# Spectral attention: gates by tanh in their bank, exponent ahead of gelu, TensorE tap sums in every second step; local attention: router logits by wider products

**Profiler page.** The page is one execution under the profiler, slowest core; times in us unless marked ns, Lnnn a source line. Parts: engine busy times, 40 slices in busy tenths (PEclk is TensorE's granted clock), DMA queues, the critical chain, the costliest instruction groups (busy, mean ns, idle before and its releaser), DMA issues. The chain is left out here.

```text
span 4065.0 us, 117344 instructions
## 1 busy us (share of the span) xinstructions
PE 3666.4 (90%) x45082; PEld 3162.5 (78%) x45082; DVE 2378.9 (59%) x6470; ACT 2074.4 (51%) x6364; POOL 1334.1 (33%) x1919
## 2 busy tenths in 40 slices
PE   8966999588846999699999999999987999999988
PEld 7866999577736999588888888888875677777765
DVE  5555554567765554444444444444437788888885
ACT  3344555344434555234444444343434688888884
POOL 2224655200005565233333333333324122222114
PEclk9987999799978999799999999999998999999999
DMA  3023433411133343300000000000000000000002
GB/s 114 32 96 117 92 90 68 127 33 53 43 110 107 87 95 73 95 3 3 3 3 2 3 3 2 3 3 3 3 11 15 1 2 2 2 2 2 2 2 92
DMA packets 137426, 162.43 MB, mean 40 GB/s; under 512 B 11056, under 2 KB 127696, under 8 KB 136912
## 3 DMA queue, kind: packets, MB, share of 16 engines
q1 hardware_dynamic: 112336, 121.71, 9.3%
q0 software_dynamic: 24576, 33.57, 4.9%
HBM read 96.39 MB, written 58.85 MB: 38 GB/s over the span
## 5 line engine op out<-in xcount | busy, mean ns | idle before, releaser
L2131 ACT ACTIVATE wa_S<-wa_S,wa_top 128x256 f32<-128x256 f32 x1024 | 511.8, 507 | 139.1 <-DVE wa_top L2195 138.2
L1790 DVE TENSOR_TENSOR so_AB<-so_rows,so_masks 128x1024 f32<-128x1024 f32 x256 | 313.6, 1225 | 246.7 <-PE so_rows L1534 227.4
L2195 DVE CUSTOM_DVE_ANT_0 wa_S<-wa_bank,wa_band 128x256 f32<-128x256 f32 x1024 | 366.9, 420 | 8.4 <-issue 8.3
L1849 POOL TENSOR_TENSOR so_state<-so_compact,so_head 128x384 f32<-128x384 f32 x224 | 185.3, 827 | 338.7 <-PE so_bankC L1601 247.6
L2057 PE MATMUL wa_bank<-ident,wa_S 128*128 128x128 f32 x2048 | 274.4, 275 | 22.2 <-ACT wa_probT L2138 22.2
L1779 DVE SCALAR_TENSOR_TENSOR so_compact<-so_compact,so_bankX 128x96 f32<-128x96 f32 x192 | 48.9, 255 | 414.2 <-PE so_bankX L1637 414.2
L2057 PEld LDWEIGHTS wa_bank<-ident,wa_S 128*128 128x128 f32 x2048 | 230.6, 141 | 67.2 <-ACT wa_S L2131 31.2
L1562 PE MATMUL so_bankJ<-so_xnT,so_w 128*128 128x128 f32 x2048 | 253.3, 277 | 1.2 <-ACT so_QT L1699 0.7
L1562 PEld LDWEIGHTS so_bankJ<-so_xnT,so_w 128*128 128x128 f32 x2048 | 242.0, 194 | 1.9 <-ACT so_QT L1699 1.0
L1725 ACT COPY so_OT<-so_bankC 128x128 f32<-128x128 f32 x256 | 68.3, 267 | 307.4 <-PE so_bankC L1601 307.4
L1844 POOL TENSOR_TENSOR so_Ug<-so_U,so_decay_t 128x128 f32<-128x128 f32 x224 | 102.4, 457 | 325.5 <-ACT so_U L1712 325.5
(11 more groups left out here) (421 smaller groups left out, 10016.7 us busy)
## 6 DMA issues: line engine op xcount, KB each, us to landing
m_w_raw<-in_L_ffn_W_dram SPq DMA_DIRECT2D x64, 512.0 KB
sum_dram<-X SPq DMA_DIRECT2D x16, 1024.0 KB, 4.4
X<-sum_dram SPq DMA_DIRECT2D x16, 1024.0 KB, 6.7
X<-in_L_attn_a_x_dram SPq DMA_DIRECT2D x8, 1024.0 KB, 11.6
xn_dram<-m2r_xn SPq DMA_DIRECT2D x16, 512.0 KB, 3.1
sp_gx<-gate_dram SPq DMA_DIRECT2D x64, 128.0 KB, 2.7
xn_dram<-m4r_xn SPq DMA_DIRECT2D x16, 512.0 KB, 3.2
out_dram<-X SPq DMA_DIRECT2D x8, 1024.0 KB, 4.4
```

What stands on the lines that cost most here:

```text
L1790: nc.vector.tensor_tensor(AB[:, t % 2].rearrange("p h m t -> p h (m t)"), rows4[:, :, 0:2 * P], masks[:].rearrange("p m t -> p (m t)")[:, ...
L1849: nc.gpsimd.tensor_tensor(state[:, t % UT], compact[:, t % UT, :, None, :].broadcast_to([P, 3, HG, DK]), head[:, None, :, None].broadcast_ ...
L2131: nc.scalar.activation(S[:, n % 2, z], S[:, n % 2, z], ACT.Exp, bias=top[:, n % 2, z:z + 1], scale=-1.0, accum_out=sums[:, i % 2, SET * c ...
L2195: nc.vector.tensor_tensor_reduce(out=S[:, n % 2, z], in0=bS[g][:, eo * SPAN:(eo + 1) * SPAN], in1=band[:], scale=-(D ** -0.5), scalar=3e38 ...
```

**Old kernel.**

- time, median of 3: 4061.22 us (4061.02 to 4061.59)
- profiled execution: 4066.78 us, span 4065.0 us
- TensorE busy, span: 3666.4 us (90%)
- VectorE, ScalarE, GpSimd busy: 59%, 51%, 33%
- local attention, last copy of the logits: at 272.8 us
- local attention, window 160 to 200 us: TensorE 40.00, VectorE 22.27, ScalarE 13.11, GpSimd 12.56 us of 40
- spectral attention, gates of the first and the last of 8 batches: at 799.8 and 1111.4 us
- spectral attention, window 960 to 1000 us: TensorE 35.09, VectorE 31.26, ScalarE 15.91, GpSimd 4.14 us of 40
- router of the next experts, first normalized tile: at 1186.5 us

**Reference program.**

```
# local attention, per group of 64 tokens
q, k, v = xh @ Wq.T + bq, xh @ Wk.T + bk, xh @ Wv.T + bv
out = softmax(q @ k.T) @ v
# router of the next block
logits = layernorm(x) @ Wg.T

# spectral attention, chunks of 64 tokens, 33 bins, k = 4 low ones
Xh = rfft(chunks, axis=2)
A_low  = block causal attention over the low bins (real and imaginary apart)
y   = depthwise causal conv of the high bins, 7 taps (real and imaginary apart)
H   = gelu(y) @ pw.T
g   = sigmoid(chunks.mean(axis=2) @ gate_w.T)
A_high = H * g + X_high
Y = irfft(concat([alpha * A_low + (1 - alpha) * X_low, A_high]))
```

**Modification.** In the spectral stage:

- `gelus`, `convolve`: in first steps (`u` even) VectorE sums all four pairs; TensorE sums the fourth in second steps alone, in `fb[1]`, behind `v_ready` of the batch being transformed.
- The gate is one `Tanh` from the bank on ScalarE; `close_gates` on VectorE is gone. `sigmoid(z) = (1 + tanh(z/2)) / 2`: the product with the gate becomes `(gx + 1) * H`, and the half goes into the constant `inv_high`.
- On ScalarE `exp_probs` comes before the gelus of the batch and does not follow a gelu of TensorE's sums any more; the `add_normal` of the first two batches goes behind the copies of the weights.

In local attention the logits are no longer computed from the finished tile. `logits = share * (P @ (v Wg)) + xn Wg * std - centre`: eight columns of `Wv.T Wg` and eight of `Wg` stand beside `wv`, so `v` has 273 columns in place of 257 and the weighing 264 in place of 256; GpSimd and VectorE have one small operation more per tile.

```diff
@@ spectral_attention, TensorE
-                def convolve(u):
+                def convolve(b):
                     c, r = ON_PE
-                    if u >= 1:
-                        pe.wait_ge(xT_ready, G * u)
+                    pe.wait_ge(v_ready, min(b + 3, BATCH))
...
-                    room = yb[3][:, 0:2 * G * BINS[r]].rearrange("p (n f) -> p n f", n=2 * G)
+                    room = fb[1][:, 0:2 * G * BINS[r]].rearrange("p (n f) -> p n f", n=2 * G)
...
                     if b >= 1:
                         logits(u - 1)
-                    if b >= 0:
-                        convolve(u)
+                    if b >= 0 and read:
+                        transform(b + 2, 2)
+                        transform(b + 2, 3)
...
@@ ScalarE
-                def copy_gates(b):
+                def bend_gates(b):
...
-                    nc.scalar.copy(zs[:, b % 2], fb[1][0:CB, 0:HID]).then_inc(z_ready, 1)
...
-                    nc.scalar.activation(g[:], zs[:, b % 2], ACT.Exp, scale=-1.0 / CH).then_inc(z_exped, 1)
+                    nc.scalar.activation(g[:], fb[1][0:CB, 0:HID], ACT.Tanh, scale=0.5 / CH).then_inc(g_ready, 1)
...
-                for i in range(2 * TB):
-                    add_normal(i)
...
+                    if b >= 1:
+                        copy_logits(u - 1)
+                    if not attend:
+                        gelu_of_pe(b)
+                        gelus(u + 1)
                     if attend:
                         exp_probs(b + 1)
-                        exp_gates(b + 1)
+                    if b >= 1:
+                        place_logits(u - 1)
...
@@ VectorE
-                def close_gates(b):
-                    dve.wait_ge(z_exped, b + 1)
-                    nc.vector.tensor_scalar(g[:], g[:], 1.0, None, ALU.add).then_inc(g_step, 1)
-                    dve.wait_ge(g_step, b + 1)
-                    nc.vector.reciprocal(g[:], g[:]).then_inc(g_ready, 1)
...
-                        for n, (c, r) in enumerate(ON_DVE):
+                        for n, (c, r) in enumerate(mine):
...
-                        nc.vector.tensor_tensor(H[:, k], yb[k][:, 0:HID], gx[:, s, k], ALU.mult).then_inc(H_ready, 1)
+                        nc.vector.scalar_tensor_tensor(out=H[:, k], in0=gx[:, s, k], scalar=1.0, in1=yb[k][:, 0:HID],
+                                                       op0=ALU.add, op1=ALU.mult).then_inc(H_ready, 1)
@@ local_attention, TensorE
-                        last = nc.tensor.matmul(ps_v[:, 0:HID + 1], xnT[:, i % 4, c], wv[:, c, :], start=(c == 0), stop=(c == HC - 1))
+                        last = nc.tensor.matmul(ps_v[:, 0:WIDE], xnT[:, i % 4, c], wv[:, c, :], start=(c == 0), stop=(c == HC - 1))
...
-                    nc.tensor.matmul(ps_o[:, 0:HID], probT[:, i % 4, :], v[:, i % 4, 0:HID], start=True, stop=True).then_inc(o_done, 1)
-
-                def turn_result(i):
...
-                def logits(i):
...
+                    nc.tensor.matmul(ps_o[:, 0:ROW], probT[:, i % 4, :], v[:, i % 4, 0:ROW], start=True, stop=True).then_inc(o_done, 1)
@@ VectorE, GpSimd
+                    nc.vector.scalar_tensor_tensor(out=R.L[:, i, :], in0=ps_o[:, HID:ROW], scalar=share[:, i % 4:i % 4 + 1],
+                                                   in1=before[:, i, :], op0=ALU.mult, op1=ALU.add).then_inc(L_ready, 1)
...
+                    nc.gpsimd.tensor_scalar(before[:, i], v[:, i % 4, RAW:WIDE], R.var[:, i:i + 1], None, ALU.mult).then_inc(before_ready, 1)
```

More of the change, by code:

```diff
@@ L763, in spectral_attention, with shared, on_dve, sums_to @@
     ON_PE = (HC - 1, 1)
-    ON_DVE = [(c, r) for c in range(HC) for r in range(2) if (c, r) != ON_PE]
-    NDVE = len(ON_DVE)
+    PAIRS = [(c, r) for c in range(HC) for r in range(2)]
+    def shared(u):
+        return u % STEPS == STEPS - 1
+    def on_dve(u):
+        return [at for at in PAIRS if not (shared(u) and at == ON_PE)]
+    def sums_to(u):
+        return sum(len(on_dve(k)) for k in range(u))
     with Stage(nc, "sp") as st:
@@ L825, in spectral_attention @@
         xn_ready, xp_ready, f_done, f_ready = (sem(n) for n in "xn_ready xp_ready f_done f_ready".split())
-        z_done, z_ready, z_exped, g_step, g_ready, g_stored = (sem(n) for n in "z_done z_ready z_exped g_step g_ready g_stored".split())
+        z_done, g_ready, g_stored = (sem(n) for n in "z_done g_ready g_stored".split())
         gx_in = [sem(f"gx_in{s}") for s in range(STEPS)]
@@ L890, in transform @@
                         pe.wait_ge(v_ready, b)
+                    if b >= 3 and n == 1:
+                        pe.wait_ge(gel_pe, b - 2)
                     for j in range(2):
@@ L989, in project_out @@
                     last.then_inc(A_done, 1)
-                def convolve(u):
+                def convolve(b):
                     c, r = ON_PE
-                    if u >= 1:
-                        pe.wait_ge(xT_ready, G * u)
-                    if u == 0:
+                    pe.wait_ge(v_ready, min(b + 3, BATCH))
+                    if b == 0:
                         pe.wait_ge(diag_ready, 1)
-                    room = yb[3][:, 0:2 * G * BINS[r]].rearrange("p (n f) -> p n f", n=2 * G)
+                    room = fb[1][:, 0:2 * G * BINS[r]].rearrange("p (n f) -> p n f", n=2 * G)
                     for tap in range(TAPS - 1, -1, -1):
                         back = TAPS - 1 - tap
-                        last = nc.tensor.matmul(room[:, :, back:], diag[:, tap], spread(u, c, r, back),
+                        last = nc.tensor.matmul(room[:, :, back:], diag[:, tap], spread(STEPS * b + 1, c, r, back),
                                                 start=(back == 0), stop=(tap == 0))
@@ L1064, in _ @@
                         scores(b + 1)
+                    else:
+                        convolve(b)
                     if b >= 1:
@@ L1084, in _ @@
                         inverse(u)
+                    if b == -1:
+                        queries(b + 2)
                     if attend:
                         turn_probs(b + 1)
-                    if read:
+                    if b >= 0 and read:
                         queries(b + 2)
@@ L1096, in _ @@
                         logits(u)
-                        convolve(u + 1)
+                    if b >= 0 and attend:
+                        convolve(b)
+                    if b >= 0:
                         turn_logits(u)
@@ L1172, in gelus @@
                 def gelus(u):
-                    for n, (c, r) in enumerate(ON_DVE):
-                        act.wait_ge(acc_ready, NDVE * u + n + 1)
+                    for n, (c, r) in enumerate(on_dve(u)):
+                        act.wait_ge(acc_ready, sums_to(u) + n + 1)
                         if u >= 2:
@@ L1236, in _ @@
                 act.wait_ge(gel_zeroed, 1)
+                for i in range(2 * TB):
+                    add_normal(i)
                 for b in range(-1, BATCH):
@@ L1252, in _ @@
                             normalize((b + 2) * TB + j)
+                    if b >= 1:
[3 more added lines that the diff above has]
+                        gelus(u + 1)
                     if attend:
                         exp_probs(b + 1)
-                        exp_gates(b + 1)
+                    if b >= 1:
+                        place_logits(u - 1)
                     if read:
-                        copy_gates(b + 2)
+                        bend_gates(b + 2)
+                    if b == -1:
+                        copy_queries(b + 2)
                     if attend:
                         copy_probs(b + 1)
-                    if read:
+                    if b >= 0 and read:
                         copy_queries(b + 2)
@@ L1271, in _ @@
                         copy_logits(u)
-                        gelu_of_pe(u + 1)
+                    if b >= 0 and attend:
+                        gelu_of_pe(b)
                         gelus(u + 1)
+                    if b >= 0:
                         place_logits(u)
@@ L1351, in convolve @@
                             else:
-                                dve.wait_ge(taps, done + NDVE * (back - 1) + n + 1)
+                                dve.wait_ge(taps, done + len(mine) * (back - 1) + n + 1)
                                 ins = nc.vector.scalar_tensor_tensor(out=to, in0=spread(u, c, r, back), scalar=dw[:, c, r, tap:tap + 1],
@@ L1403, in _ @@
                         shift_scores(b + 1)
+                    else:
+                        convolve(u + 1)
                     if b >= 0 and read:
@@ L1408, in _ @@
                         share_scores(b + 1)
-                        close_gates(b + 1)
+                    if b >= 0 and read:
+                        copy_spectrum(b + 2, 2)
+                        copy_spectrum(b + 2, 3)
                     if b >= 0:
-                        if read:
-                            copy_spectrum(b + 2, 2)
-                            copy_spectrum(b + 2, 3)
                         close(u)
@@ L2255, in local_attention @@
     E = 8
```

(64 more changed lines are left out.)

83 lines of the change are left out of this document (40 added, 43 removed).

**After the run.** The kernel now needs 2.1% less time.

The kernel after takes 3974.28 us (median of four runs, 3971.16 to 3985.05), beside 4061.4 us before: a ratio of 0.9785, 95% interval 0.9773 to 0.9797. The profiled execution of after is the slowest of its four, 3985.05 us, so its trace shows some 11 us more than the median.

What follows compares the result with a forecast made beforehand. Local attention was taken as bound by TensorE, the spectral stage by TensorE with a 3.5 us stop per batch ahead of the gates. Two terms of 29 us less made 4061 less 58, 4003 us, range 3976 to 4030 us.

Steps and rivals of the forecast that it cites:

- Term one: Local attention: turn of the result and logits leave TensorE's loop, 0.51 us for each of 64 tiles, 29 us less.
- the size of a turn: Local attention, per tile: 0.58 us saved on TensorE, some 0.07 us given back by wider products, so 0.51 us.
- The preparation: Local attention: small products ahead of the loop and their copies, to cost perhaps 4 us.
- VectorE and GpSimd have room in local attention: Local attention: the small operations added on VectorE and GpSimd fit into their idle time.
- The prediction's way to the other side: Spectral chain 3 us longer per batch, first exponent held up 9 us, local attention gains nothing: about 4094 us; slower 0.04.
- Term two: Spectral stage: seven batches give 27 us, its start and end together some 2 us, 29 us less.
- start and end of the stage: Spectral stage outside the seven batches: some 2 us less together.
- 3.8 us per batch: Spectral stage: TensorE's 3.5 us stop ahead of the gates and 2.3 us of tap sums go, partly overlapping; 3.8 us gained.
- 44.5 us per batch: Spectral stage before the change: the pace of a batch, with TensorE busy most of it.
- VectorE's added tap sums come where it waits for TensorE: Spectral stage: VectorE's six or seven more tap operations, 2.4 us per batch, fall where it waits for TensorE.
- TensorE's tap sums saved are time saved: Spectral stage: TensorE's 2.3 us of first-step tap sums go, counted within the gain of 3.8 us per batch.

**Why the prediction was wrong.**

Faster was right, and the mechanisms of both parts were found in the runs; the sum was not right. 58 us were forecast, in two halves of 29, and 87 were measured (4061.4 to 3974.3 us). Both halves were too small.

**What made the kernel faster.** Two independent things. Local attention gave 37 us in the traces; with the spectral part of the change alone the kernel took 4013.4 us, so 39 us by the medians. The spectral stage gave 47 us, 30 of them in the five full rounds from the third batch to the eighth, which went from 47.1 to 41.2 us. The main cause there is that a chain over three engines became shorter: exponent on ScalarE, sums of the probabilities and reciprocal of the gates on VectorE, copy of the spectrum, gates' product on TensorE, which stood 3.5 us per round at its end. With the exponent behind the logits and the gates on VectorE put back together, the wait of 3.5 us returned and the round took 45.5 us; with TensorE's tap sums of the first step put back as well, 47.2 us, all of the pace of before. Each put back alone changed a round by 0.6 us or less by the means, and by 1.3, 1.0 and 0.4 us in rounds in which the clock did not fall.

**Term one, local attention: 29 us forecast, 36.9 measured. The step that failed is the size of a turn, and a stop that no term had.** The prediction took 0.58 us for the turn of the result and the logits and subtracted 0.07 for wider products, so 0.51 us per tile. The turn shrank from 3.64 to 3.04 us, by 0.60. From the start of the projection of `v` to the start of the weighing it went from 1.45 us (160.48 to 161.93) to 0.92 (161.30 to 162.22), 0.53 us, near the forecast. The rest is in the weighing: from its start to that of the next transpose 0.52 us before and 0.44 after, with eight more columns. Before, its weight load began 0.02 us ahead of it (161.91), behind four products of eight columns; after, 0.23 us ahead (161.99), under the products of `v`. That the short products kept the load from being hidden is read from these starts and was not tried by itself.

The stop is where the variances of the last 32 tiles are computed. TensorE waited there 2.99 us for ScalarE's copy of the turned result, a copy that the change removes, and the granted clock from 125 to 140 us was 0.77; now it waits 1.25 us for the sum of the residual, at full clock. That is 5.0 of the 36.9 us. Over the 63 intervals between the first and the last masked scores the loop took 39 us less, this stop included (29.1 to 261.2 before, 34.6 to 227.7 after). The preparation cost 5.5 us (4 were forecast), and the end, from the last masked scores to the router, was 3.4 us shorter (17.0 to 13.6), which the prediction had left out.

**VectorE and GpSimd have room in local attention: right.** The small operations take 0.23 and 0.31 us, and a plain turn does not wait for them. The prediction's way to the other side, in which the moved additions of the residual hold up the stage's start, did not come either: put back, they made the spectral stage 2.5 us longer.

**Term two, spectral stage: 29 us forecast, 46.8 measured. The steps that failed are the start and end of the stage, put at 2 us, and the 3.8 us per batch.**

- *Start and end of the stage, some 2 us: the largest miss.* They were 14.2 and 3.1 us. From the stage's first tile to the third gates it took 78.5 us before and 64.3 after. With only the 16 additions of the normalized tile put back ahead of the weights' copies, the stage was 2.5 us and the kernel 4.3 us longer. With exponent, gates and tap sums put back together, this stretch took 66.6 us, 2.3 more than after. So some 9 of the 14.2 us have no run that shows their cause. The traces show one part that may be in them: before, TensorE stood 6.3 us for the probabilities of the first batch; after, the queries of the second batch stand ahead of them, and its wait there is one of 4.0 us for the gates (the row of before, then that of after):

```profile
PE sp_bank L962 <- DVE sp_late L1333: 6.3, 1, 6.3
```

```profile
PE sp_bank L940 <- ACT sp_g L1142: 4.0, 1, 4.0
```

- *3.8 us per batch, seven batches.* The size was wrong: in a round of before without a fall of the clock, 45.8 us, and one of after, 40.5 us, the gain is 5.3 us. The starts of the products show 3.5 (wait ahead of the gates) + 2.5 (tap sums) - 2.0 (new wait of a transform for the first half of the spectrum) - 0.4 (new wait of the channel products for a copy of the logits) = 3.6 us, so the prediction's sum of two gains that overlap was near. What it missed is a wait of 1.4 us of a transform for a normalized tile in every round of before, which is gone after; the remaining 0.2 us are small differences in spacing. With only the exponent's place put back, that wait is there again, 1.3 us. It is this row of before, three rounds:

```profile
PE sp_bank L893 <- ACT sp_xn L1115: 4.2, 3, 1.4
```

- *The clock, which no term of the sum had.* Four of the five rounds before took 47.4 us in place of 45.8: about the 3.5 us wait TensorE's granted clock fell, and the eight inverse products behind it took 3.34 us in place of 1.99. In the kernel after, two of five rounds took 42.2 in place of 40.5 us. So falls cost 1.3 us per round before and 0.7 after, and the difference brings the gain from 5.3 to the 5.9 us between the means.
- The 44.5 us per batch, which did not enter the sum, were an average in which the first round is short (31.7 us); a full round was 47.1 us.

**VectorE's added tap sums come where it waits for TensorE: right.** Per round it has a fourth pair, seven operations of some 0.34 us by their starts (24 in 8.19 us), and no wait of TensorE for the gelus appears in the rounds.

**TensorE's tap sums saved are time saved: only together with the rest.** The same products put back into first steps, unused, left the kernel at 3971.6 us against 3974.3, a difference that stages without an edit can make alone. In the new order they fill TensorE's wait for the spectrum. In the order of before they stood ahead of the turn of the logits, and the exponent behind that: with the exponent back they cost 2.0 us per round (41.8 to 43.7).

**What to carry to other kernels.**

Where an engine is 90% busy, look at the one wait per round that it has and follow it back over the other engines; here a reciprocal on 16 partitions and the place of one exponential in a queue held the busiest engine for 3.5 us. Undo such steps in pairs before calling one of them worthless: alone the three cost 1.3, 1.0 and 0.4 us per round, together 5.1, since the slack that the others had made hid part of each. Take the pace of a pipeline from full rounds, not from first to last, and compare rounds at the same granted clock: the means of 41.8 and 41.2 us hid half of what a step cost. And give the start and the end of a stage terms of their own; here they were 17 of the 47 us.

**What the runs showed that was not expected.**

**A wait of TensorE costs more than its length.** Rows of before with the eight inverse products behind the gates, one round without and one with a fall of the clock, and then the stretch of the second, whose granted clock is 0.59:

```profile
886.01 1.99 PE L1023 MATMUL sp_bank<-sp_late,sp_inv_high 128*128 128x256 f32 x8
```

```profile
979.51 3.34 PE L1023 MATMUL sp_bank<-sp_late,sp_inv_high 128*128 128x256 f32 x8
```

```profile
979.00:983.00 4.00, 4.00 (x14) 2.62 (x16) 1.01 (x6) 0.36 (x1) 3.38 (x27) 0.59 0.48 133
```

The second stretch lies mostly at the lower of the two levels, 1.2 GHz. The Trainium skill, "TensorE: Matmul & The Clock Gate", Part 1, says that the gate grants the full clock or half of it and nothing between; the traces here have no third level either. In the kernel after, the two falls came at the transform that waits 2.0 us for the spectrum. With seven unused tap products of TensorE put into that wait in each first step, it was busy 202.57 of 204.40 us, the clock was 1.00 throughout and every round took 40.88 us. Such products cost 0.35 us in a round without a fall (40.53) and saved 1.3 in one with a fall (42.2). A wait does not always bring a fall: one of the rounds of before had none behind its 3.5 us, and with the exponent's place and the unused products put back together five rounds with a wait of 1.6 us had none.

**The end of the stage may depend on it too.** From the eighth gates to the next router the kernel after and the kernel after with only the exponent put back behind the logits differ by 8.6 us:

```profile
991.50:1101.80 110.30, 82.73 (x756) 61.73 (x754) 72.76 (x210) 34.42 (x89) 1.62 (x14) 0.88 0.16 50
```

```profile
990.80:1092.50 101.70, 78.35 (x754) 59.83 (x754) 72.99 (x213) 34.68 (x89) 4.13 (x33) 0.95 0.18 54
```

At 0.88 the stretch spent 2 x 0.12 x 110.3 = 26 us at half clock, at 0.95 2 x 0.05 x 101.7 = 10 us; 16 us more at half speed are 8 us of work, about the difference. This is arithmetic, not an experiment: no run changed the clock and nothing else. With the gates on VectorE and the unused tap products put back, the exponent ahead as after, the clock held as well, and the stretch was only 4.1 us shorter than after, with the unused products of two more rounds in it:

```profile
995.80:1102.00 106.20, 81.34 (x782) 63.55 (x782) 75.28 (x215) 34.71 (x90) 4.15 (x33) 0.96 0.18 53
```

Why the clock held better in these two kernels is open.

**Stages that nobody changed move by 9 us.** From the second router's first tile to the end the traces have 2873.3 to 2882.8 us for the same instructions. A difference of 5 to 10 us between two medians is therefore not read as an effect of an edit unless the edited stage shows it.

**The tanh needed no table of its own.** A table here is what ScalarE loads before it can compute another kind of function. In the five full rounds ScalarE loads a table twice per round, ahead of the exponent and ahead of the gelus, five times each before and after. Groups of ScalarE in the kernel after, 785 to 991 us (line, operation, count, busy us, mean ns, idle us before):

```profile
L1195 ACT ACT_TABLE_LOAD x5 | 6.4, 1283 | 0.1
L1161 ACT ACT_TABLE_LOAD x5 | 6.4, 1283 | 0.1
```
